# Local attention block: inverse roots on VectorE, the mask as eight small products, and some projection products in two halves

## The edit

The ten refining operations on GpSimd become six on VectorE, with other polynomial factors, and a constant factor of the new polynomial goes into the rotary tables. The floor of the sums of squares becomes a scalar_tensor_tensor with the same result. The two mask products become eight, of 64 rows by 32 columns each, over the same 512 columns, and the opening mask is built for them. A table gives, for each projection, how many of its first products (0 to 6) are done as two of 256 columns; over both blocks this adds 1413 products.

```diff
+IN_HALVES = (
+    ("000000400666601666000010003600000000022666000020",
...
+ROOT_LEAD = 0.27406619329149995
+ROOT_FACTORS = ((-0.9034896806386632, 1.7067896912217941), (-4.2420135386446685, 5.265389317482745))
...
+        ORDER = PLACE
...
+                halved = int(in_halves[L][3 * t + ORDER[k]])
                 for g in range(2):
-                    cols = slice(g * T, (g + 1) * T)
-                    pe.matmul(M.bank[bank + g], z_lo[:, r, tokens], w[:, 0, cols], start=True, stop=False)
-                    pe.matmul(M.bank[bank + g], z_hi[:, r, tokens], w[:, 1, cols], start=False, stop=False)
-                    mm = pe.matmul(M.bank[bank + g], z_hi[:, r, tokens], w[:, 0, cols], start=False, stop=True)
+                    for j, (z, h) in enumerate(((z_lo, 0), (z_hi, 1), (z_hi, 0))):
+                        pieces = 2 if 3 * g + j < halved else 1
+                        for n in range(pieces):
+                            a, b = n * T // pieces, (n + 1) * T // pieces
+                            mm = pe.matmul(M.bank[bank + g][:, a:b], z[:, r, tokens], w[:, h, g * T + a:g * T + b],
+                                           start=(j == 0), stop=(j == 2), skip_group_check=True)
...
                 for c in range(2):
-                    pe.matmul(M.bank[YB + c], M.ident16[:, :],
-                              M.mask[:, int(i > 0), :].rearrange("p (o k) -> p o k", o=1).broadcast_to([P, PAIRS, 2 * WINDOW]),
-                              start=True, stop=False, skip_group_check=True)
+                    r = 64 * c
+                    for w in range(TILES):
+                        seen = M.mask[r:r + 64, int(i + w > 0), :].rearrange("p (o k) -> p o k", o=1)
+                        pe.matmul(M.bank[YB + c][32 * w:32 * (w + 1), :], M.ident16[r:r + 64, r:r + 32],
+                                  seen.broadcast_to([64, PAIRS, 2 * WINDOW]), start=True, stop=False, skip_group_check=True)
...
-            def root(L, t):            # GpSimd: ten operations on [128, 32], each after the one before
...
-                if live(n - 1):
-                    root(L, n - 1)
...
-                dve.tensor_scalar(ssq[:, :], ssq[:, :], 1e-24, None, ALU.max).then_inc(floor_ready, 1)
+                dve.scalar_tensor_tensor(out=ssq[:, :], in0=ssq[:, :], scalar=1e-24, in1=ssq[:, :], op0=ALU.max,
+                                         op1=ALU.max).then_inc(floor_ready, 1)
...
+            def root(L, t):
+                step = (L * TS + t) * 5
+                (a, b), (c, d) = ROOT_FACTORS
+                dve.wait_ge(guess_ready, upto(L, t))
+                dve.tensor_tensor(rt[:, :], rg[:, :], rg[:, :], ALU.mult).then_inc(root_step, 1)
+                dve.wait_ge(root_step, step + 1)
+                dve.tensor_tensor(rt[:, :], rt[:, :], ssq[:, :], ALU.mult).then_inc(root_step, 1)
+                dve.wait_ge(root_step, step + 2)
+                dve.scalar_tensor_tensor(out=rv[:, :], in0=rt[:, :], scalar=c, in1=rt[:, :], op0=ALU.add,
+                                         op1=ALU.mult).then_inc(root_step, 1)
+                dve.scalar_tensor_tensor(out=ru[:, :], in0=rt[:, :], scalar=a, in1=rt[:, :], op0=ALU.add,
+                                         op1=ALU.mult).then_inc(root_step, 1)
+                dve.wait_ge(root_step, step + 3)
+                dve.scalar_tensor_tensor(out=rv[:, :], in0=rv[:, :], scalar=d, in1=rg[:, :], op0=ALU.add,
+                                         op1=ALU.mult).then_inc(root_step, 1)
+                dve.wait_ge(root_step, step + 5)
+                dve.scalar_tensor_tensor(out=rn[:, :], in0=ru[:, :], scalar=b, in1=rv[:, :], op0=ALU.add,
+                                         op1=ALU.mult).then_inc(root_ready, 1)
...
                     floored(L, n)
                     guess(L, n)
+                    root(L, n)
...
-    tab = np.stack(tabs).astype(f)
+    tab = (np.stack(tabs) * ROOT_LEAD).astype(f)
...
-    opening = (np.arange(P) < WINDOW)[:, None] & (k < WINDOW)
-    return np.concatenate([np.where(seen & ~opening, 0.0, MASKED), np.where(seen, 0.0, MASKED)], 1).astype(np.float32)
+    opening = seen & (k >= WINDOW)
+    return np.concatenate([np.where(opening, 0.0, MASKED), np.where(seen, 0.0, MASKED)], 1).astype(np.float32)
```

More of the change, by code:

```diff
@@ L59 @@
 NEWTON = 11
+IN_HALVES = (
+    ("000000400666601666000010003600000000022666000020",
+     "666000010000500003266600000466600046026600003666",
+     "600002166600000566656000016600000000066666266600",
+     "000366600046026600000000066666266600000566600046",
+     "006600000000166666466600000266600046026600003666",
+     "600002166600000666666000005600000000066666466666"),
+    ("266666001666000010026603666016600046026640000566",
+     "600002166600000566600046026600004666636000016600",
+     "000366600046026600000000066666266600000566600046",
+     "006600000000166666166600000566600046026660000366",
+     "600002166600000566600046026600004666600005605600",
+     "000366600046026600000000066666266600000566600036"),
+)
+ROOT_LEAD = 0.27406619329149995
+ROOT_FACTORS = ((-0.9034896806386632, 1.7067896912217941), (-4.2420135386446685, 5.265389317482745))
 def inverse_sqrt(dve, step, done, src, x, y, t, op, guard):
@@ L504, in _, with local_transformer_block @@
                                   ALU.add).then_inc(x_updated, 1)
-def local_transformer_block(nc, M, W, name):
+def local_transformer_block(nc, M, W, name, in_halves):
     TS = SEQS * TILES
@@ L557, in local_transformer_block @@
         rc_k = sb("rc_k", [P, 2, INNER])
-        ssq, rn, rt, ru = (sb(n, [P, 2 * HEADS]) for n in ("ssq", "rn", "rt", "ru"))
+        ssq, rn, rg, rt, ru, rv = (sb(n, [P, 2 * HEADS]) for n in ("ssq", "rn", "rg", "rt", "ru", "rv"))
         qk_q, qk_k = (sb(n, [P, PAIRS, 2, DH]) for n in ("qk_q", "qk_k"))
@@ L1049, in _ @@
             pool.wait_ge(cleared, 3)
-            def root(L, t):
[L1053 to L1076, removed]
             def total_of(L, t, rotated, rc, rs, added):
@@ L1197, in floored @@
                 dve.wait_ge(q_totalled, upto(L, t))
-                dve.tensor_scalar(ssq[:, :], ssq[:, :], 1e-24, None, ALU.max).then_inc(floor_ready, 1)
+                dve.scalar_tensor_tensor(out=ssq[:, :], in0=ssq[:, :], scalar=1e-24, in1=ssq[:, :], op0=ALU.max,
+                                         op1=ALU.max).then_inc(floor_ready, 1)
             def guess(L, t):
                 dve.wait_ge(floor_ready, upto(L, t))
-                dve.tensor_scalar(rn[:, :].bitcast(I32), ssq[:, :].bitcast(I32), -0.5, float(0x5F3759DF), ALU.mult,
+                dve.tensor_scalar(rg[:, :].bitcast(I32), ssq[:, :].bitcast(I32), -0.5, float(0x5F3759DF), ALU.mult,
                                   ALU.add).then_inc(guess_ready, 1)
+            def root(L, t):
[16 more added lines that the diff above has]
+                                         op1=ALU.mult).then_inc(root_ready, 1)
             def by_sine(L, t, c, bank, rs, rotated):
@@ L1696, in program @@
         early.close()
-        local_transformer_block(nc, M, A, "loc0")
+        local_transformer_block(nc, M, A, "loc0", IN_HALVES[0])
         with ExitStack() as late:
@@ L1704, in program @@
             layernorm_block(nc, M, M.x, M.xh, "ln5", M.zs)
-        local_transformer_block(nc, M, A, "loc1")
+        local_transformer_block(nc, M, A, "loc1", IN_HALVES[1])
         with nc.Block() as block:
```

## What the kernel has to compute

```python
def l2norm(t):
    return t / jnp.maximum(jnp.linalg.norm(t, axis=-1, keepdims=True), 1e-12)

def local_attention(q, k, v):          # windows of 32 queries, 64 keys each
    ...
    mask = (it < jb) | (it > jb + w) | (jb == -1)
    sim = jnp.einsum('bhwie,bhwje->bhwij', bq, bk2) * QK_SCALE
    sim = jnp.where(mask, -jnp.finfo(sim.dtype).max, sim)
    attn = jax.nn.softmax(sim, -1)
    ...
def attn_layer(x, Wqkv, qs, ksc, Wo):
    qkv = x @ Wqkv
    q, k, v = jnp.split(qkv, 3, -1)
    ...
    q = l2norm(q) * qs
    k = l2norm(k) * ksc
    q = q * cos * scale + rotate_half(q) * sin * scale
    k = k * cos * inv + rotate_half(k) * sin * inv
    out = local_attention(q, k, v)
    ...
    return out @ Wo
for i in range(DEPTH):
    x = attn_layer(shift_tokens(x), Wqkv[i], q_scale[i], k_scale[i], Wo[i]) + x
    x = ffn_layer(shift_tokens(x), ln_g[i], ln_b[i], W1[i], b1[i], W2[i], b2[i]) + x
```

## The kernel as it stood

| | |
|---|---|
| time, median of 3 | 4261.99 us (4258.85 to 4272.53) |
| profiled execution | 4261.74 us |
| its span | 4259.6 us |
| TensorE products busy | 3932.8 us (92%) |
| TensorE weight loads busy | 2869.3 us (67%) |
| VectorE busy | 3300.0 us (77%) |
| ScalarE busy | 2639.7 us (62%) |
| GpSimd busy | 2976.8 us (70%) |
| instructions | 151475 |
| granted TensorE clock, mean | 0.972 of full speed |

### Its profile

The page is one execution under the profiler, slowest core; times in us unless marked ns, Lnnn a source line. Parts: engine busy times, 40 slices in busy tenths (PEclk is TensorE's granted clock), DMA queues, the critical chain, the costliest instruction groups (busy, mean ns, idle before and its releaser), DMA issues. The chain is left out here.

```text
span 4259.6 us, 151475 instructions
## 1 busy us (share of the span) xinstructions
PE 3932.8 (92%) x66376; PEld 2869.3 (67%) x66376; DVE 3300.0 (77%) x4155; ACT 2639.7 (62%) x3184; POOL 2976.8 (70%) x3649
## 2 busy tenths in 40 slices
PE   8999969999999999999878887699999999999997
PEld 5655657777777777777633333577777777777775
DVE  4535558888888888888668884788888888888885
ACT  4524436667667767667537774467667667667664
POOL 2202158888889888888634440788898888888884
PEclk9999989999999999999979998899999999999998
DMA  4304323233233322322100000332333323233221
GB/s 153 126 11 142 111 82 84 76 96 84 79 87 85 89 76 80 94 69 73 50 11 1 1 1 1 101 85 79 84 82 85 91 76 89 76 91 84 75 73 43
DMA packets 169728, 316.93 MB, mean 74 GB/s; under 512 B 39336, under 2 KB 43056, under 8 KB 166640
## 3 DMA queue, kind: packets, MB, share of 16 engines
q1 hardware_dynamic: 153520, 241.18, 20.8%
q0 software_dynamic: 15552, 66.07, 5.0%
HBM read 92.03 MB, written 20.05 MB: 26 GB/s over the span
## 5 line engine op out<-in xcount | busy, mean ns | idle before, releaser
L697 PE MATMUL psum<-loc_w_hl,loc_z_lo 128*128 128x512 f32 x1152 | 512.9, 445 | 37.0 <-DMA loc_w_hl<-parted 25.6
L1193 DVE TENSOR_REDUCE loc_ssq<-loc_sq 128x16 f32<-128x1024 f32 x384 | 464.7, 1210 | 24.7 <-POOL loc_rn L1076 24.7
L1080 POOL TENSOR_TENSOR loc_rc_k<-loc_rc_k,loc_rs_k 128x1024 f32<-128x1024 f32 x192 | 454.1, 2365 | 18.5 <-DVE loc_rs_k L1207 18.5
L1080 POOL TENSOR_TENSOR loc_rc_q<-loc_rc_q,loc_rs_q 128x1024 f32<-128x1024 f32 x192 | 459.1, 2391 | 0.0
L938 ACT ACTIVATE loc_sq<-psum 128x1024 f32<-128x1024 f32 x192 | 196.5, 1023 | 422.9 <-PE psum L699 417.8
L1188 DVE TENSOR_TENSOR loc_rc_q<-psum,loc_rot 128x1024 f32<-128x1024 f32 x192 | 235.0, 1224 | 287.9 <-ACT loc_sq L933 152.1
L698 PE MATMUL psum<-loc_w_hl,loc_z_hi 128*128 128x512 f32 x1152 | 455.8, 396 | 1.0 <-issue 1.0
L699 PE MATMUL psum<-loc_w_hl,loc_z_hi 128*128 128x512 f32 x1152 | 454.8, 395 | 0.3 <-issue 0.3
L794 PE MATMUL psum<-loc_PT,loc_V 64*64 64x32 f32 x24576 | 404.3, 220 | 6.1 <-issue 5.4
L794 PEld LDWEIGHTS psum<-loc_PT,loc_V 64*64 64x64 f32 x24576 | 381.1, 135 | 31.8 <-issue 8.4
L1099 POOL TENSOR_TENSOR loc_prob<-loc_prob,loc_recip 128x1024 f32<-128x1024 f32 x192 | 365.4, 1903 | 31.0 <-DVE loc_recip L1230 30.7
(11 more groups left out here) (198 smaller groups left out, 9670.8 us busy)
## 6 DMA issues: line engine op xcount, KB each, us to landing
loc_V<-loc_V SPq DMA_DIRECT2D x1152, 128.0 KB, 2.4
loc_V<-loc_V SPq DMA_DIRECT2D x672, 64.0 KB, 2.0
loc_w_hl<-parted POOLq DMA_DIRECT2D x72, 512.0 KB, 4.8
parted<-moe_halves POOLq DMA_DIRECT2D x18, 1024.0 KB, 5.2
moe_spread<-moe_gates SPq DMA_DIRECT2D x64, 256.0 KB, 4.0
moe_raw<-in_wqkv POOLq DMA_DIRECT2D x18, 512.0 KB, 6.0
moe_w<-in_moe_w SPq DMA_DIRECT2D x32, 256.0 KB, 3.3
loc_wo<-in_wo SPq DMA_DIRECT2D x12, 512.0 KB, 6.1
```

Of the source, the lines that this page charges most:

```text
L697: pe.matmul(M.bank[bank + g], z_lo[:, r, tokens], w[:, 0, cols], start=True, stop=False)
L1080: pool.tensor_tensor(rc, rc, rs[:, :], ALU.add).then_inc(added, 1)
L1193: dve.tensor_reduce(ssq[:, a:a + HEADS], heads(sq[:, :]), AX_X, ALU.add).then_inc(totalled, 1)
```

## Expected

TensorE was taken to set the pace in the local blocks, busy 382 of 400 us. Mask -54, waits -50, halves +28 and boundaries -15 summed to -91 us, giving 4171 us, range 4110 to 4240.

## On the chip

The kernel needs nearly the same time, 0.27% less.

The change makes the program 0.27% faster: 4252.73 us against 4261.61 us, medians of 20 runs each, ratio 0.9973 with a 95% interval of 0.9964 to 0.9982. The forecast was 4171 us.

The account below looks back on a forecast made before the run.

Parts of the forecast that it names:

- the mask: Eight mask products side by side ahead of the scores: 0.35 us instead of 0.63, 0.28 us per step, 54 us saved.
- the waits for GpSimd: TensorE's waits for the scaled q in both local blocks, 29.0 and 40.5 us: 50 of those 70 us to go.
- the halved products: Projection products done as two halves: 1413 products added, about 0.02 us more for each pair, 28 us in all.
- what new packet boundaries could give back: TensorE's idle time put down to issue, about 25 us over both blocks, as the bound: 15 us gained.
- The floor: Floor operation on VectorE: loses most of its mean of 1013 ns, taking 0.15 us where nothing disturbs it.
- The slower side: Eight mask products run serially, about 1.7 us, and root operations delay q's rotation: about 4400 us; chance of slower 0.07.

## Looking back

### Why the prediction was wrong

The forecast was 4171 us, 91 us below the time before; measured were 9 us below it. It priced four terms: the mask, the waits for GpSimd, the halved products, and what new packet boundaries could give back. The first three had the right sign. The failed step is the fourth: it took the stalls of the kernel before, some 25 us, as a bound on what instruction delivery could do, and expected 15 us of gain. Delivery cost 103 us more. With it fails what the first two terms took for granted, that saved work and saved waits of TensorE come off the time in full.

In TensorE's time over both blocks, the mask's work fell by 57 us, idle time other than stalls fell by 81, the stalls rose by 103, and the remaining work grew by 27 us, 10 of them the halves. That leaves 8 us.

**The main cause.** TensorE's instructions come in packets of 256, and a boundary is passed 2.15 us after the start of its packet at the earliest. The scores of one step are 256 small instructions (128 loads, 128 products) that TensorE runs through in about 1.5 us, less time than a packet needs. In the kernel before it often waited for GpSimd's scaled q, 49 waits of 1.5 us on average, and the next packet could come in meanwhile: none of the 45 boundaries right behind such a wait was passed with a stall over 0.3 us. Without these waits more packets come late. With only the roots moved to VectorE, and each instruction of TensorE as before, idle time other than at boundaries fell by 78 us, the stalls at boundaries rose from 23 to 92 us, and the kernel took 4250.7 us against 4256.8, no difference clear of noise. That is 69 of the 103 us. Of the other 34, 29 came with the small mask products (121.5 us of stalls with the halves left out). Where the boundaries fall counts too: with all of them 128 instructions earlier the stalls were 95.5 us. What decides when the next packet is asked for, and so why it is late so often without the long waits, is not known.

**The waits for the scaled q** were expected to shrink by 50 of 70 us. They went almost altogether (75.5 us to 0.4), and idle time other than stalls fell by 81 us in all. GpSimd did deliver earlier; that the time falls with the waits did not come true.

**The mask** was priced at 0.35 us for eight products side by side, 54 us saved. They took 0.41 us from first start to last end, and the mask's time fell by 57 us, 13 of them given back in the transposition ahead of it. The mask stands right ahead of the scores, so a stretch that ends with the arrival of a packet is not shortened by it; that this is where the saved time went is argued, not shown. With the mask alone changed the stalls rose by 20 us, the other waits by 13.5, and the kernel took 4268.4 us against 4256.8, 0.33% slower by the ratio. The two blocks took 8.3 us longer from first to last product in its trace; why is open.

**The halves** were priced at 28 us, 0.02 us for each of 1413. The trace has 1493 of them, and the price had no working: the forecast set 0.23 us for 512 columns beside 0.124 us for 128 columns of full precision, and neither is the rate of 256 columns. With no product halved the projections took 9.6 us less, 6 ns for each half added, and the kernel took 4254.4 us against 4256.8 before, with 121.5 us of stalls. The table moves stalls from the scores and values into the projections without lowering their sum (121.5 us without it, 126 with it). Where the boundaries fall can give time back, but not through this table: with all boundaries 128 instructions earlier the stalls fell from 126 to 95.5 us, the two blocks took 20.5 us less, and the kernel took 4239.6 us against 4256.8 before, though 10 us more were spent ahead of the first block.

**VectorE** was expected at 14.2 us per step and stood at 361.5 us in 25 steps, 14.5. The floor was expected to lose most of its 1013 ns and kept 746. It mattered little here: TensorE waited for VectorE for 29.5 us in the local blocks, 23.3 before, most of it around the feed-forward part.

**The slower side** named in the forecast, eight mask products in a row at 1.7 us, did not happen.

**What was ruled out.** The packets are not held up by the loads that rearrange the values: with nine of ten of them left out the change kept 121 us of stalls (4255.1 us) and the kernel before 21 (4265.6 us, both against 4269.0 us for the kernel before as it is). Nor is a short hold enough: with the roots alone moved and TensorE held 0.3 us in each step the stalls stayed at 97 us and the kernel took 4307.1 us against 4256.4. Where the packet that feeds a boundary had started under 3.0 us ahead of it, the next was late in 315 of 368 cases, and where over 3.5 us, in none of 59, counted at the end of the scores in eleven traces. That fits a delay that passes from packet to packet until a long wait ends it, but exceptions elsewhere leave the rule open.

### What to carry to other kernels

Where an engine runs through hundreds of small instructions, its waits for others may hide the delivery of its own instructions, so price a removed wait only after checking what the same stretch costs without it: idle time put down to issue, at instruction numbers of equal remainder modulo 256, is the sign. A stall seen today is no bound on the stalls of a faster kernel. Try each part of a change alone before adding up their gains: here the roots alone gave 0.13%, with an interval that holds no change, the mask alone cost 0.33%, and the whole change gained 0.27%.

### What the runs showed of the hardware

- One packet of 16384 bytes feeds 256 of TensorE's instructions, and in no trace had the packet after the next started at a boundary (it came 2.5 us behind it at the earliest). The shortest time from a packet's start to the first instruction beyond its boundary was 2.15 to 2.19 us in each of the eleven traces.
- Right behind a wait of TensorE over 0.7 us no boundary of the kernel before was passed with a stall over 0.3 us (0 of 45), against 86 of 457 boundaries with the roots alone, where such waits are missing.
- Eight bf16 products of 64 rows by 32 columns over 512 columns each finished in 0.41 us together, where one lasts 0.39 us; the two full-array ones took 0.59 us.
- A small VectorE operation with two tensor operands (the floor, 128x32) lasted from 0.154 to 2.05 us in the change's trace, and with one operand from 0.146 to 2.04 us before, so the slow cases did not go with the one-operand form: between 2800 and 3200 us the mean fell from 1013 to 746 ns only.
- Cutting the data queue's share from 20.8% to 6.0% moved neither the change's time against the kernel before (ratio 0.9972, and 0.9973 with all loads) nor how many of TensorE's packets in the local blocks started over 2 us after their boundary (165 and 164).
